# Expert outputs weighed and gated by slot and accumulated into the output, without a combination stage

### What is the reference?

```python
vals, idx = jax.lax.top_k(logits, K)          # K = 2
topk_w = jax.nn.softmax(vals, axis=-1)
...
a = xf @ W1a_e + b1a_e
b = xf @ W1b_e + b1b_e
y = jax.nn.silu(a) * b @ W2_e + b2_e
return (acc + w_e[:, None] * y, None)         # over the 8 experts
...
x = x + gb * _L1_ffn_ref(h, ...)
```

### What was edited?

`combine` is gone. `layer1` keeps with every scattered row the difference of the token's two best logits (a third extra column), no longer computes the weights, and SyncE stores x to `out` during `layer1`. `routed_experts` computes a weight for each slot (GpSimd raises e to the difference, VectorE does the rest), ScalarE and VectorE spread it over the gate of the token's batch into `y_gate`, VectorE multiplies `y` by it, and GpSimd's indirect transfers add the rows to `out`. Empty slots are filled from an input `empty_slots` (before: zeros) and point to 512 rows past the tokens. `y_ready`, for which the next tile's first down product waits, is now signalled by the multiplication.

```diff
 layer1 (SyncE)
+                for j in range(NCH):
+                    sp.wait_ge(x3_ready, j + 1)
+                    rows = rows_of(j)
+                    sp.dma_start(out[rows.start * P:rows.stop * P, :].rearrange("(u p) d -> p u d", p=P), k.x[:, rows, :]
+                                 ).then_inc(k.x3_stored, 16)
...
 layer1 (VectorE)
+                    gaps = row_ids[:, :, GAP - D].rearrange("p (n c u) -> p n c u", n=B, c=CPS)[:, n0:n1, c, :]
+                    best_of = [best[:, q, c, lo:hi].rearrange("p (n u) -> p n u", n=n1 - n0) for q in range(2)]
+                    c_own.add(nc.vector.tensor_tensor(gaps, best_of[1], best_of[0], ALU.subtract))
...
-                c_own.wait()
-                nc.vector.tensor_tensor(gap[:, :, :], best[:, 1, :, :], best[:, 0, :, :], ALU.subtract).then_inc(gap_ready, 1)
-                dve.wait_ge(exp_ready, 1)
-                token_weights()
...
 routed_experts (SyncE)
-                        sp.wait_ge(y_to_ready, t)
+                        sp.wait_ge(weights_ready, t)
...
 routed_experts (ScalarE)
+                def half_gate_of_y(t):
+                    act.wait_ge(weights_ready, t + 1)
+                    if t:
+                        act.wait_ge(y_ready, t)
+                    for u in range(SIZES[t] // P):
+                        nc.scalar.activation(y_gate[:, u, :], k.mods[1][:, 0, GB, :], ACT.Copy,
+                                             scale=batch_weight[:, t % 2, 0, u:u + 1]).then_inc(half_gated, 1)
...
+                        if f == TURN_AT:
+                            half_gate_of_y(t)
...
 routed_experts (VectorE)
+                def weigh(t):
+                    blocks = SIZES[t] // P
+                    c = Count(dve, weight_own, WEIGHT_OWN * t)
+                    token, chosen_first, owner = x[:, 0:blocks, TOKEN], x[:, 0:blocks, FIRST], k.owner_ids[:, t:t + 1]
+                    exps, chosen, total, w = (b[:, 0:blocks] for b in (gap_exp, chosen_exp, exp_sum, weight))
+                    dve.wait_ge(gap_exp_ready, t + 1)
...
+                    for b, side in enumerate((ALU.is_lt, ALU.is_ge)):
+                        last = nc.vector.scalar_tensor_tensor(out=batch_weight[:, t % 2, b, 0:blocks], in0=token, scalar=float(T), in1=w,
+                                                              op0=side, op1=ALU.mult)
+                    last.then_inc(weights_ready, 1)
+
+                def gate_of_y(t):
+                    blocks = SIZES[t] // P
+                    dve.wait_ge(weights_ready, t + 1)
+                    for u in range(blocks):
+                        dve.wait_ge(half_gated, blocks_to[t] + u + 1)
+                        last = nc.vector.scalar_tensor_tensor(out=y_gate[:, u, :], in0=k.mods[1][:, 1, GB, :],
+                                                              scalar=batch_weight[:, t % 2, 1, u:u + 1], in1=y_gate[:, u, :],
+                                                              op0=ALU.mult, op1=ALU.add)
+                    last.then_inc(gate_ready_y, 1)
...
                     if f == LAG - 1 and t:
                         take_y(t - 1)
                     dve.wait_ge(hidden_high, n)
                     nc.vector.tensor_tensor(hidden[:, (n - 1) % NHID, LO, 0:size], gate[:, f % 2, 0:size],
                                             hidden[:, (n - 1) % NHID, HI, 0:size],
                                             ALU.subtract).then_inc(hidden_ready, 1)
+                    if f == LAG - 1 and t:
+                        weigh_y(t - 1)
...
                     nc.vector.tensor_tensor(y[:, 0:blocks, :], p_y[:, 0:blocks, :],
-                                            b2[:, t % 2, :].unsqueeze(1).to_broadcast([P, blocks, D]), ALU.add).then_inc(y_ready, 1)
+                                            b2[:, t % 2, :].unsqueeze(1).to_broadcast([P, blocks, D]), ALU.add).then_inc(y_biased, 1)
+
+                def weigh_y(t):
+                    blocks = SIZES[t] // P
+                    dve.wait_ge(y_biased, t + 1)
+                    dve.wait_ge(gate_ready_y, t + 1)
+                    nc.vector.tensor_tensor(y[:, 0:blocks, :], y[:, 0:blocks, :], y_gate[:, 0:blocks, :], ALU.mult).then_inc(y_ready, 1)
...
+                        if f == GATE_AT:
+                            gate_of_y(t)
+                        if f == WEIGHTS_AT and not last_tile(t):
+                            weigh(t + 1)
...
 routed_experts (GpSimd)
-                        pool.indirect_dma_start(out=k.y_rows[:, :],
+                        pool.indirect_dma_start(out=out[:, :],
                                                 out_offset=bass.IndirectOffsetOnAxis(ap=y_to[:, t % 3, u:u + 1], axis=0),
-                                                in_=y[:, u, :], in_offset=None).then_inc(y_stored, 16)
+                                                in_=y[:, u, :], in_offset=None, compute_op=ALU.add).then_inc(y_stored, 16)
...
+                    nc.gpsimd.tensor_tensor(gap_exp[:, 0:blocks], euler[:, 0:blocks], x[:, 0:blocks, GAP], ALU.pow
+                                            ).then_inc(gap_exp_ready, 1)
...
+                pool.wait_ge(k.x3_stored, 16 * NCH)
...
                     if t:
                         scatter(t - 1)
+                    if not last_tile(t):
+                        gap_exponential(t + 1)
...
-        routed_experts(nc, a, k)
-        end_stage(nc)
-        combine(nc, a, k, out)
+        routed_experts(nc, a, k, out)
```

More of the change, by code:

```diff
@@ L59 @@
 NSLOT = E1 * REGION + ST
-SW = D + 2
+SW = D + 3
+TOKEN, FIRST, GAP = D, D + 1, D + 2
 CLEAR = TPC * P
-SECOND = NTOK + SPT
-YROWS = SECOND + NTOK + 1
+OUT_ROWS = NTOK + CLEAR
 PAIR = B * TPC
@@ L636, in attention @@
         gates_own = m.sem("b_gates_own")
-        slot_zeros = k.mods[1][:, :, :, :].rearrange("p b s d -> p (b s d)")[:, 0:CLEAR // P * SW]
-        slot_zeros_set, slots_cleared = m.sem("slot_zeros_set"), m.sem("slots_cleared")
+        slot_empty = k.mods[1][:, :, :, :].rearrange("p b s d -> p (b s d)")[:, 0:CLEAR // P * SW]
+        slot_empty_loaded, slots_cleared = m.sem("slot_empty_loaded"), m.sem("slots_cleared")
         CLEARS = NSLOT // CLEAR
@@ L781, in _ @@
                     load(s)
-                nc.gpsimd.memset(slot_zeros, 0.0).then_inc(slot_zeros_set, 1)
                 for s in range(NS):
@@ L805, in clear_slots @@
                 def clear_slots(rows):
-                    sp.dma_start(k.x_slots[rows, :].rearrange("(p u) d -> p (u d)", p=P), slot_zeros).then_inc(slots_cleared, 16)
+                    sp.dma_start(k.x_slots[rows, :].rearrange("(p u) d -> p (u d)", p=P), slot_empty).then_inc(slots_cleared, 16)
                 def stage(s, buf, more, loads):
@@ L814, in stage @@
                             place(turned[0], (buf + TURN_MAXIMA[n][1]) % NBUF, turned[1])
+                sp.dma_start(slot_empty, a["empty_slots"]).then_inc(slot_empty_loaded, 16)
                 clear_last_stage(sp)
@@ L818, in _ @@
                     place(0, 0, c)
-                sp.wait_ge(slot_zeros_set, 1)
+                sp.wait_ge(slot_empty_loaded, 16)
                 clear_slots(slice((CLEARS - 1) * CLEAR, CLEARS * CLEAR))
@@ L1392, in _, with layer1 @@
                 finish(NT - 1, 1)
-def layer1(nc, a, k):
+def layer1(nc, a, k, out):
     with ExitStack() as stack:
@@ L1435, in layer1 @@
         run = m.sb("r_run", [P, PAIR, E1])
-        gap, weight_sum = m.sb("r_gap", [P, CPS, PAIR]), m.sb("r_weight_sum", [P, CPS, PAIR])
-        pair_weights = m.sb("r_pair_weights", [P, 2, CPS, PAIR])
         count_i, half_i = m.sb("r_count_i", [P, E1], I32), m.sb("r_half_i", [P, E1], I32)
@@ L1469, in layer1 @@
         chosen_ready, counted, ranked, slots_ready = (m.sem("r_" + n) for n in ("chosen_ready", "counted", "ranked", "slots_ready"))
-        total_ready, gap_ready, exp_ready = m.sem("r_total_ready"), m.sem("r_gap_ready"), m.sem("r_exp_ready")
+        total_ready = m.sem("r_total_ready")
         scattered = k.scattered
@@ L1683, in _ @@
                 copy(2, 2 * LAST + 1)
-                act.wait_ge(gap_ready, 1)
-                nc.scalar.activation(pair_weights[:, 1, :, :], gap[:, :, :], ACT.Exp).then_inc(exp_ready, 1)
             @block.tensor
@@ L1943, in place @@
                         dve.wait_ge(slots_ready, 2 * g + q + 1)
[L1945 to L1952, removed]
                 aggregate(nc, c_own, k).then_inc(ve_all, 1)
@@ L2064, in _, with routed_experts @@
                 ts(k.owner_ids[:, :], used[:, 1, :], 1.0, None, ALU.add)
-def routed_experts(nc, a, k):
+def routed_experts(nc, a, k, out):
     with ExitStack() as stack:
@@ L2082, in routed_experts @@
         x = m.sb("f_x", [P, SPT, SW])
-        second, dump = m.sb("f_second", [P, SPT]), m.sb("f_dump", [P, SPT])
-        dump_no = m.sb("f_dump_no", [P, SPT])
+        euler, gap_exp = m.sb("f_euler", [P, SPT]), m.sb("f_gap_exp", [P, SPT])
+        chosen_exp, exp_sum = m.sb("f_chosen_exp", [P, SPT]), m.sb("f_exp_sum", [P, SPT])
```

(72 more changed lines are left out.)

### What did one profiled run look like?

How to read it: one execution, slowest core, us unless ns; L and a number is a source line. 1 busy time by engine, 2 the same in 40 slices (tenths; PEclk the granted TensorE clock), 3 DMA queues, 4 the chain that set the end, 5 groups by cost and what they waited for, 6 DMA issues and landing times. The chain is left out here.

```text
span 2443.1 us, 38931 instructions
## 1 busy us (share of the span) xinstructions
PE 2206.5 (90%) x12968; PEld 1404.2 (57%) x12968; DVE 1711.2 (70%) x2748; ACT 1272.3 (52%) x2452; POOL 874.4 (36%) x1057
## 2 busy tenths in 40 slices
PE   7878999999999999988999699972999999999991
PEld 5762333333333333326777456652888888888891
DVE  8968787878778787825788778864555555555566
ACT  3332767777677777773233244431555555555552
POOL 3543321303121211212455422445344534444351
PEclk9985999999999999998999898885999999999996
DMA  6499116355261710004000100112554434454426
GB/s 213 143 201 131 28 62 105 92 111 90 87 105 71 148 71 36 10 1 134 1 0 0 34 0 1 35 41 84 184 182 136 145 133 140 153 181 135 143 74 219
DMA packets 140247, 235.78 MB, mean 97 GB/s; under 512 B 14817, under 2 KB 105569, under 8 KB 138657
## 3 DMA queue, kind: packets, MB, share of 16 engines
q1 hardware_dynamic: 124416, 181.18, 21.5%
q0 software_dynamic: 14544, 48.05, 11.2%
q10 hardware_dynamic: 1104, 4.20, 1.2%
HBM read 150.58 MB, written 82.42 MB: 95 GB/s over the span
## 5 line engine op out<-in xcount | busy, mean ns | idle before, releaser
L228 DVE TENSOR_REDUCE tile_max<-p_m 128x2 f32<-128x1024 f32 (+1 forms) x628 | 642.2, 1065 | 137.5 <-PE p_m L220 69.2
L929 ACT ACTIVATE probs<-p_s 128x512 f32<-128x512 f32 (+3 forms) x1280 | 596.2, 534 | 242.7 <-PE p_s L834 237.6
L2210 PE MATMUL p_up<-f_xT,f_w 128*128 128x512 f32 (+1 forms) x2304 | 464.3, 351 | 11.0 <-issue 6.4
L2210 PEld LDWEIGHTS p_up<-f_xT,f_w 128*128 128x128 f32 x2304 | 368.4, 188 | 64.3 <-issue 14.5
L776 POOL TENSOR_SCALAR_AFFINE_SELECT probs<-probs 128x128 f32<-128x128 f32 x512 | 145.6, 294 | 701.3 <-ACT probs L929 692.7
L834 PE MATMUL p_s<-qa,ka 99*128 99x512 bf16 (+3 forms) x1280 | 352.1, 351 | 12.7 <-ACT probs L929 6.9
L217 PE MATMUL p_m<-ka,qa 96*128 96x512 bf16 (+1 forms) x1256 | 353.3, 364 | 11.1 <-DVE tile_max L228 5.0
L2379 POOL TENSOR_TENSOR f_w<-f_raw,f_w 128x1024 fp32r<-128x1024 f32 x95 | 232.2, 2453 | 357.8 <-ACT f_w L2265 357.8
L848 PE MATMUL p_o<-probs,va 128*32 128x512 f32 (+3 forms) x2560 | 301.5, 541 | 1.8 <-issue 1.5
L2225 PE MATMUL p_y<-f_w,f_hidden 128*128 128x256 f32 x1872 | 251.1, 280 | 1.0 <-DVE f_hidden L2332 0.6
L217 PEld LDWEIGHTS p_m<-ka,qa 96*128 96x128 bf16 x1256 | 108.4, 99 | 238.2 <-DVE tile_max L228 133.8
(11 more groups left out here) (278 smaller groups left out, 2620.4 us busy)
## 6 DMA issues: line engine op xcount, KB each, us to landing
x_slots<-mods SPq DMA_DIRECT2D x73, 516.0 KB, 4.3
f_raw<-in_W SPq DMA_DIRECT2D x24, 1024.0 KB, 11.1
f_raw<-in_W1a SPq DMA_DIRECT2D x23, 1024.0 KB, 6.4
f_raw<-in_W1b SPq DMA_DIRECT2D x23, 1024.0 KB, 8.6
qk_scr<-parts SPq DMA_DIRECT2D x48, 256.0 KB, 2.8
qa<-qk_scr POOLq DMA_DIRECT2D x42, 256.0 KB, 15.8
ka<-qk_scr POOLq DMA_DIRECT2D x42, 256.0 KB, 17.5
v_scr<-wqkv_raw SPq DMA_DIRECT2D x32, 256.0 KB, 3.8
```

Of the source, the lines that this page charges most:

```text
L228: return nc.vector.tensor_reduce(out=k.tile_max[:, 2 * hp:2 * hp + 2, i, bank], in_=products[:, :, 0:width], op=ALU.max, axis=AX.X)
L929: nc.scalar.activation(probs[:, (buf * UNITS + n) % NPROBS, h, lo:CH], p_s[:, s_bank(("exp", HG * n + h), buf), lo:CH], ACT.Exp, scale=DH ...
L2210: last = nc.tensor.matmul(p_up[:, f % 2, ab, 0:size], w1[:, wh, ab * KT + kt, f * P:(f + 1) * P], xT[:, t % 2, xh, kt, 0:size], start=(kt, ...
```

### How long did it take before?

| what | value |
|---|---|
| time, median of 3 runs | 2437.87 us (2437.28 to 2439.87) |
| span of the profiled execution | 2443.1 us |
| first load of `combine` issued (SyncE, L2405) | 2399.88 us |
| last indirect transfer of y issued (GpSimd, L2371) | 2396.36 us, 0.96 us long |
| TensorE busy, 1800 to 2100 us (routed experts) | 296.35 of 300 us, granted clock 1.00 |
| VectorE, ScalarE, GpSimd busy in the same stretch | 166.61, 163.80, 136.60 us |
| transfers in the same stretch | DMA share 0.44, 149 GB/s |
| TensorE busy, 2400 to 2443 us (`combine`) | 0.00 us |

### Did it help?

Change in run time: +0.76%.

The changed kernel takes 2455.91 us (median of 4 runs, 2454.91 to 2458.61), the kernel before 2438.87 us in runs beside it (2437.28 to 2440.19). The ratio is 1.0076, with a 95% interval of 1.0064 to 1.0088.

The account below looks back on a forecast made before the run. The prediction took TensorE to bound the routed stage, about 296 of 300 us busy, with the combination stage serial behind it. Sum: 2437.9 - 43.2 + 2 + 16.5 + 12 = 2425 us, range 2405 to 2447.

Parts of the forecast that it names:

- 28.5 were forecast: Routed stage, tile changes: 16.5 us at least for VectorE's added operations, plus 12 us for waits on GpSimd's weight pieces.
- The combination stage is worth 43 us less 2: End of kernel: removing the serial combination stage takes 43.2 us off; last accumulating transfers and one multiply give back about 2.
- Taking the weights' arithmetic out of layer 1 gains nothing: Layer 1: removing the weights' arithmetic gives nothing, as VectorE then waits for the same slot counts.
- 16.5 us for the operations: Tile changes, TensorE waiting for multiplied y: 9 whole-to-half at 1.5 us, 6 whole-to-whole at 0.5 us, at least.
- 12 for GpSimd's pieces: Tile changes: VectorE's product waiting out GpSimd's weight pieces costs 12 us; which goes first was called open.
- "about a third" of 33: Share taken of 33 us, the loss if the product waits for a whole GpSimd piece at all 15 tile changes.
- the 15 places forecast: Tile changes where TensorE was to wait for multiplied y: 9 from whole to half tile, 6 from whole to whole.
- "The gates, weights and powers in mid-tile fit into VectorE's and ScalarE's idle time": Routed stage, mid-tile: the added gates, weights and powers fit into idle time, with no cost entered in the sum.

### Why was the prediction wrong?

The forecast was 2425 us and faster; it measured 2455.91 us against 2438.87, slower by 0.76%. The main cause: the change removes a stage of 43 us at the end and puts its arithmetic, in another form, into the tiles of the routed stage, where the queues of VectorE and GpSimd had no room for it in the half tiles. The routed stage grows by 61.6 us, where 28.5 were forecast. With the whole of that arithmetic left out the kernel took 2407.90 us, 0.9864 of the kernel before; with only the multiplication of y left out 2424.76 us, 0.9930; with all of it 1.0076. Per half tile that is 23.5, 25.5 and 28.0 us, against 22.7 before the change. Built up one thing at a time, the 61.6 us are 14.7 with none of the arithmetic, 16.1 for gates, weights and powers, 19.5 for the multiplication and 11.3 for the signal that TensorE gets only behind it.

- The combination stage is worth 43 us less 2: right. From the last reading of y to the end 49.5 us became 8.0, 41.5 less.
- Taking the weights' arithmetic out of layer 1 gains nothing: its reason held, yet the routed stage starts earlier. The first reading of y comes 6.8 us earlier in the profile of the change, and 5.4 to 13.5 us earlier in all seven profiles with it, against the one profile of before. Part of this is spread between executions: layer 0's experts, which the change does not touch, start between 0.3 us later and 6.9 us earlier in these profiles; from there to the first reading they take 3.8 to 6.6 us less. Near the routing's end VectorE gets its last slot counts 3.8 us earlier (1680.04 against 1683.78), and that lead was there at 1640 already; the arithmetic of the weights stood in a gap of 2 us, in which VectorE now waits. What gave the lead is open.
- The next tile waits for the multiplied y, 16.5 us for the operations and 12 for GpSimd's pieces ("about a third" of 33): the mechanism was right, and the sum near. The profile shows 34.4 us in the 15 places forecast. The share for the pieces was a guess, and mis-sized: GpSimd's piece went first at all nine changes from whole to half (3.6 us each, 2.1 of them the piece, 19 us in all) and at none of the six from whole to whole (0.34 us). That these waits come near the forecast does not confirm their price: with the signal given early they vanish and the stage is only 11.3 us shorter, while the product, in a kernel where TensorE does not wait for it, takes 19.5. The starts of subtract and piece are 0.1 us apart or less: before the change the subtract still got in ahead of the piece and took 0.42 us; now it lasts 2.56 us. When GpSimd's last piece was made to wait for y, the subtract took 0.42 us again and the wait fell to 1.5 us. The Trainium skill says in SBUF — State Buffer, section Who interferes with whom, that a VectorE instruction with two SBUF inputs contends with a GpSimd instruction that reads SBUF, and that the order of issue decides who blocks. The trace agrees in both directions: the subtract was held up by the piece, and the piece took 3.46 us instead of 2.40 behind VectorE's product.
- "The gates, weights and powers in mid-tile fit into VectorE's and ScalarE's idle time": this is the step that failed. It put at nothing what costs 16 us without the product (0.9930 against 0.9864). The forecast compared sums, VectorE busy 167 of 300 us; but the order of a queue decides. In a half tile one block takes TensorE 2.1 us. VectorE has to serve it within two blocks, and in that tile it also has to read a whole tile's y (1.22 us), multiply it (1.21), do two pieces of W2 and the rest of x for a whole tile (1.23 each), and then wait for GpSimd's power, which stands behind four transfers of 1.55 us. The chain of waits through one half tile of the changed kernel (start us, us, what) shows it:

```profile
2038.77 1.55 POOL out L2410
2040.31 1.10 POOL f_gap_exp L2420
2041.44 0.22 DVE f_chosen_exp L2323
2041.66 0.09 DVE f_exp_sum L2325
2041.78 0.22 DVE f_chosen_exp L2326
2042.00 0.10 DVE f_exp_sum L2328
2042.12 0.17 DVE f_weight L2329
2042.32 0.23 DVE f_batch_weight L2331 x2
2042.55 0.41 DVE f_gate L2355
...
2043.30 1.05 ACT f_w L2263
2044.43 2.38 POOL f_w L2431
...
2046.89 3.03 PE p_up L2208 x12
```

  GpSimd's last transfer, its power, seven small operations of VectorE, the gate product, ScalarE's rounding and GpSimd's next weight piece follow each other, and only then TensorE starts the next whole tile, 1.5 us late. In the changed kernel the profile names this wait in one half tile only; in seven others TensorE is idle there for about 1.1 us with nothing named. With the product left out it shows in all eight half tiles that a whole one follows, 12.0 us in all, and the waits for the gate product rise from 6.6 to 13.8 us. How much of it is the wait for the power and how much the operations themselves is not separated.
- The costs were added as if they stood apart. They share VectorE's queue, so that taking one away lets the next show: with TensorE released when y is taken, the 34.4 us of waits for y vanished, 26.9 us of waits for VectorE's gate product and 9.0 us for GpSimd's pieces came up, and the time fell to 1.0049 of before only.
- Not in the sum: the routed stage is 14.7 us longer even without any of the added arithmetic. 6.8 us are in the 14 tiles with slower blocks. 7.9 are in the nine half tiles, where the subtract loses to GpSimd's piece and TensorE waits 6.6 us in all for VectorE.
- Not thought of: TensorE's clock and its pace. In the 26 us around a long wait the granted clock is 0.93 instead of 1.00, and 12 up products of a half tile take 2.43 us instead of 1.58. With the product left out the granted clock of the same stretch is 1.00. And every block of a whole tile takes 4.20 us instead of 4.13, in tiles without any wait too.

### What carries over to other kernels?

When a serial stage is folded into a pipelined one, price it in the tile with the least room, here the half tile that still carries the previous whole tile's output: list what each queue does there in order, with what each item waits for, rather than the share of busy time. Before trusting the price of one wait, run the kernel with all of the added work left out: taking off the wait alone gave 0.27%, leaving out the added work 2.1%. A signal that lets another engine go on belongs at the instruction that frees its buffer, but moving it pays only if the queue behind it has room.

### What did the runs show of the hardware?

- Where the tiles stand in SBUF changed TensorE's pace. With f_xT and the tiles behind it moved by 96 bytes, to exactly 4096 bytes from where they stood before the change, a block of 24 products took 4.13 us; without, 4.20, at a granted clock of 1.00 in both. Which operand and which bits of the address matter was not tried.
- Two engines that come to a pair of operations within 0.1 us of each other can change places through a small change elsewhere. GpSimd's piece held up VectorE's subtract (2.56 us instead of 0.42) at nine tile changes; with the tiles moved by 96 bytes it held up the subtract at five and the product behind it (3.36 us instead of 1.21) at four. Either way TensorE waited 3.6 to 3.7 us; with the piece held back, 1.5.
- An indirect transfer that adds costs GpSimd 1.55 us to issue, a plain one 0.97 to 1.03; with plain transfers the changed kernel took 2454.29 us instead of 2455.91, within the intervals.
